# x2 and the attention's residual seeded in PSUM, gates in halves, tile 0 normalised on ScalarE

## The edit

- The residual: VectorE (at the fourth attention unit) instead of GpSimd adds the bias to it. TensorE writes each accumulator once with a product that marks it, ScalarE copies the residual over that, and the output projection's products all add to it. The statistics and the normalisation then read the accumulator.
- The gates of tile 0 and tile 1 are made in halves, between the turns and products of x1.
- Tile 0 of the group norm and of the second layer norm is normalised by ScalarE (`scale_rows`), from a scale and a bias that VectorE makes (`give_norm`); tile 1 stays on VectorE.
- The expert's input bank is marked once, ScalarE copies x2 into it for every expert (`seed_input`), and the product adds to it; VectorE's addition is gone. The flat router bank moves from bank 3 to bank 2 for this.
- At the start and in the loop of the experts the operations of ScalarE and VectorE have another order, and the shared expert's first output product is cut in two.

```diff
                 pool.wait_ge(wv_hi_ready, k + 1)
                 pool.tensor_tensor(Wv_lo[k][:, :], Wv[:, k * KV * DH:(k + 1) * KV * DH], Wv_hi[k][:, :], ALU.subtract
                                    ).then_inc(wv_lo_ready, 1)
-            pool.wait_ge(own_in, 32)
-            for i in range(TILES):
-                pool.tensor_tensor(tile(xo, i), tile(xo, i), bo[:, :], ALU.add).then_inc(xb_ready, 1)
...
+            def mark_acc(i):
+
+                pe.matmul(acc_bank[i][:, 0:D], x_hi[:, 0:P], x_hi[:, 0:D], start=True, stop=True).then_inc(acc_marked, 1)
+
...
-                if n == KV:
-                    pe.wait_ge(exp_ready, UNITS - 1)
+                if j == 0:
+                    pe.wait_ge(acc_seeded, i + 1)
...
                     of_w = Wo_hi[head * 2 // H][:, head % (H // 2) * D:(head % (H // 2) + 1) * D], Wo_lo[:, head * D:(head + 1) * D]
-                    mm = product(acc_bank[i][:, 0:D], parts(OT_hi[n % 2], OT_lo[n % 2], h * P, P), of_w,
-                                 head == 0, head == H - 1)
+                    of_o = parts(OT_hi[n % 2], OT_lo[n % 2], h * P, P)
+                    for o, w in ((0, 0), (0, 1), (1, 0)):
+                        mm = pe.matmul(acc_bank[i][:, 0:D], of_o[o], of_w[w], start=False, stop=True, skip_group_check=True)
                 mm.then_inc(wo_done, 1)
...
                 part = u - UNITS // 2
+                if part == 0:
+                    pe.wait_ge(gram_out, 1)
+                    mark_acc(0)
                 if part >= 0:
                     values(part)
                 if 1 <= part < KV - 1:
                     out_project(part - 1)
+                if part == KV - 1:
+                    pe.wait_ge(exp_ready, UNITS - 1)
+                    mark_acc(1)
...
             cross_scores(0)
-            gates(0)
+            gates(0, (0,))
             turn_x1(1)
+            gates(0, (1,))
             cross_queries(1)
+            gates(1, (0,))
             cross_scores(1)
-            gates(1, (0,))
...
             beta_out(0)
             residual_out(1)
-            beta_out(1, (0,))
             for i in range(TILES):
-                pe.wait_ge(yn_ready, i + 1)
+                if i:
+                    beta_out(1, (0,))
+                pe.wait_ge((norm_done, yn_ready)[i], 1)
                 for k in range(DK):
                     mm = pe.transpose(y_turn_bank[i][:, k * P:(k + 1) * P], Yn[:, i * D + k * P:i * D + (k + 1) * P],
                                       ident[:, :])
...
-            keep_busy(o2_bank[1], 5)
+            pe.wait_ge(first_split, 2)
+            pe.matmul(xe_bank[:, :], w_hi[0][:, 0:P], w_hi[0][:, 0:512], start=True, stop=True)
+            keep_busy(o2_bank[1], 4)
             for i in range(TILES):
-                pe.wait_ge(x_ready, TILES + i + 1)
+                if i:
+                    pe.wait_ge(x_ready, TILES + 1)
+                else:
+                    pe.wait_ge(norm_done, 2)
                 for k in range(DK):
                     mm = pe.transpose(x2_turn_bank[i][:, k * P:(k + 1) * P], x2[:, i * D + k * P:i * D + (k + 1) * P],
                                       ident[:, :])
...
-            def shared_out(t):
-                for n in range(SI):
+            def shared_out(t, blocks=range(SI)):
+                for n in blocks:
                     if t == 0:
+                        if n == 0:
+                            pe.wait_ge(shares_ready, 1)
                         pe.wait_ge(sinner_ready, n + 1)
                     mm = pe.matmul(shared_out_bank[:, t * D:(t + 1) * D], shared_inner[n][:, t * P:(t + 1) * P],
                                    route_w[:, SD_AT + n * D:SD_AT + (n + 1) * D], start=n == 0, stop=n == SI - 1)
-                mm.then_inc(share_y, 1)
+                if blocks[-1] == SI - 1:
+                    mm.then_inc(share_y, 1)
...
             def expert_inputs(f):
                 g, e = f // HALF_E, f % HALF_E
-                if f:
-                    pe.wait_ge(xe_lo_ready, f)
-                else:
-                    keep_busy(shared_out_bank, 2)
-                    pe.wait_ge(shares_ready, 1)
+                pe.wait_ge(xe_seeded, f + 1)
                 if e == 0:
                     pe.wait_ge(mu_hi_ready, g + 1)
                     pe.wait_ge(mu_split, 4 * g + 4)
...
                 for k in range(DK):
                     at = e * D + k * P
                     mm = pe.matmul(xe_bank[:, k * TOK:(k + 1) * TOK], mu[g][0:SK, at:at + P], soft_stack[g],
-                                   start=True, stop=True)
+                                   start=False, stop=True, skip_group_check=True)
                 mm.then_inc(xe_ready, 1)
...
             expert_inputs(0)
-            shared_out(0)
+            shared_out(0, (0,))
             low_rank(0)
+            shared_out(0, (1, 2))
             expert_inputs(1)
             shared_out(1)
...
+            def seed_acc(i):
+                act.wait_ge(xb_ready, TILES)
+                act.wait_ge(acc_marked, i + 1)
+                act.activation(acc_bank[i][:, 0:D], tile(xo, i), ACT.Copy).then_inc(acc_seeded, 1)
+
             def values_hi(n):
...
                 part = u - UNITS // 2
+                if part == 0:
+                    seed_acc(0)
                 if part >= 0:
...
             values_hi(KV)
+            seed_acc(1)
             values_hi(KV + 1)
...
                 ins.then_inc(beta_gates, 1)
+            def scale_rows(n, use, dst, src):
+                act.wait_ge(norm_given, use + 1)
+                act.activation(dst, src, ACT.Identity, bias=less[:, use:use + 1], scale=rstd[n][:, 0:1]).then_inc(norm_done, 1)
+
             deviations(3, TILES, range(TILES))
-            deviations(1, 2 * TILES, range(TILES))
+            scale_rows(3, 0, tile(Yn, 0), o2_bank[0][:, 0:D])
+            deviations(1, 2 * TILES, (0,))
+            scale_rows(1, 1, tile(x2, 0), out_bank[0][:, 0:D])
+            deviations(1, 2 * TILES, (1,))
...
+
+            def seed_input(f):
+                if f:
+                    act.wait_ge(xe_lo_ready, f)
+                else:
+                    act.wait_ge(out_ready, TILES)
+                    act.wait_ge(x2_turned, 1)
+                    act.wait_ge(x2T_act, 1)
+                    act.wait_ge(x2T_dve, 1)
+                act.activation(xe_bank[:, :], x2T[:, :], ACT.Copy).then_inc(xe_seeded, 1)
+
+            seed_input(0)
...
             def input_hi(f):
-                act.wait_ge(xe_out, f + 1)
+                act.wait_ge(xe_ready, f + 1)
                 if f == 0:
                     act.wait_ge(op_ready, TILES)
                 act.activation(xe_hi[f % 2], xe_bank[:, :], ACT.Copy).then_inc(xe_hi_ready, 1)
...
+            input_hi(0)
             stack_part(1)
-            input_hi(0)
+            seed_input(1)
             low_part(0)
             for f in range(F):
                 more = f < F - 2
+                if f + 1 < F:
+                    input_hi(f + 1)
                 if f:
                     inner_part(f - 1, 2)
                 if more:
                     weights_hi(f + 2, 0)
-                if f + 1 < F:
-                    input_hi(f + 1)
+                    seed_input(f + 2)
...
+
+            def give_norm(n, order, use):
+
+                dve.wait_ge(std_ready, order + 1)
+                dve.reciprocal(rstd[n][:, 0:1], std[n][:, 0:1]).then_inc(rstd_ready, 1)
+                dve.wait_ge(rstd_ready, order + 1)
+                dve.tensor_scalar(less[:, use:use + 1], mv[n][:, 0:1], rstd[n][:, 0:1], -1.0, ALU.mult, ALU.mult
+                                  ).then_inc(norm_given, 1)
...
             def residual1(i):
                 dve.wait_ge(wo_done, (i + 1) * KV)
-                dve.wait_ge(xb_ready, TILES)
-                dve.tensor_tensor(tile(x1, i), acc_bank[i][:, 0:D], tile(xo, i), ALU.add).then_inc(r_ready, 1)
-                dve.wait_ge(r_ready, i + 1)
-                statistics(0, 0, i, tile(x1, i))
+                statistics(0, 0, i, acc_bank[i][:, 0:D])
             def norm1(i):
-                normalise(0, 0, i, tile(x1, i), tile(x1, i)).then_inc(x_ready, 1)
+                normalise(0, 0, i, tile(x1, i), acc_bank[i][:, 0:D]).then_inc(x_ready, 1)
...
                     out_weights_lo(u - 2)
+                if u == 3:
+                    dve.wait_ge(own_in, 32)
+                    for i in range(TILES):
+                        dve.tensor_tensor(tile(xo, i), tile(xo, i), bo[:, :], ALU.add).then_inc(xb_ready, 1)
...
-            for i in range(TILES):
-                normalise(3, TILES, i, tile(Yn, i), o2_bank[i][:, 0:D]).then_inc(yn_ready, 1)
+            give_norm(3, TILES, 0)
+            normalise(3, TILES, 1, tile(Yn, 1), o2_bank[1][:, 0:D]).then_inc(yn_ready, 1)
...
             for i in range(TILES):
                 dve.wait_ge(out_ready, i + 1)
                 statistics(1, 2 * TILES, i, out_bank[i][:, 0:D])
```

(68 more changed lines are left out.)

## The computation

```python
# 1: self-attention, 16 query heads of 128 on 4 key/value heads
x1 = layernorm(x + softmax(Q @ K.T * scale) @ V @ Wo + bo)
# 2: retention against a context, 2 heads of 128, summed over the batch
masked = scores * decay
A = maximum(abs(masked.sum(axis=0)), 1.0)
Y = (O - O.mean(-1)) / sqrt(O.var(-1) + 1e-3) * gamma + beta      # O = A @ V
x2 = layernorm(x1 + (relu(x1 @ wg) * Y) @ wo)
# 3: mixture of 8 experts, all of them run on all tokens, and a shared expert
scores = softmax(x2 @ gate_weight.T);  flat = top 6 of 64, others 0
soft = softmax(where(flat == 0, -1e9, flat), -1)                   # (token, expert, 8)
xe = x2 + soft[:, f] @ mask_up[f].T
y += share[f] * fused(silu(fused(xe, gate)) * fused(xe, up), down)  # fused: matrix + low rank
out = layernorm(x2 + y + shared_expert(x2))
```

## Where the time went without the edit

| | |
|---|---|
| runs, us | 180.35, 181.81, 198.19 (median 181.81) |
| the profiled execution's own time | 179.91 us |
| its span on the slowest core | 178.1 us (all cores 177.3 to 178.1) |
| granted TensorE clock | 0.993 to 0.999 |
| busy TensorE, VectorE | 167.8 us (94%), 121.0 us (68%) |
| busy ScalarE, GpSimd | 101.1 us (57%), 94.6 us (53%) |
| chain that ended last | TensorE 89%, VectorE 7%, ScalarE 1% |

### One profiled run, no edit

One profiled execution on the slowest core, in us unless ns is written; L12 is line 12 of the kernel. 1 busy time (PEld: TensorE's weight loads), 2 busy tenths in 40 slices (PEclk: granted clock), 3 DMA queues, 4 the chain that ended last, 5 costly groups with the idle time before them and its releaser, 6 DMA issues.

```text
span 178.1 us, 3439 instructions; the slowest of 8 cores (177.3 to 178.1 us)
## 1 busy us (share of the span) xinstructions
PE 167.8 (94%) x1218; PEld 150.1 (84%) x1218; DVE 121.0 (68%) x281; ACT 101.1 (57%) x274; POOL 94.6 (53%) x87
## 2 busy tenths in 40 slices
PE   7999999999999999999979979989899999999980
PEld 7988998999997777899956767869799999999960
DVE  0148666366697887752426755766799999999674
ACT  4057658399886767354135151624977767856341
POOL 0036005085897458900006999995689889882000
PEclk9999999999999999999999999999999999999999
DMA  5799999988960000391599898013923991000001
GB/s 146 205 242 293 207 363 328 330 283 227 337 267 7 0 0 0 132 294 70 199 125 350 257 334 306 10 52 113 260 65 83 272 267 75 4 0 0 6 0 61
DMA packets 9442, 29.25 MB, mean 164 GB/s; under 512 B 2128, under 2 KB 4176, under 8 KB 7888
## 3 DMA queue, kind: packets, MB, share of 16 engines
q1 hardware_dynamic: 9424, 29.03, 54.4%
HBM read 28.69 MB, written 0.33 MB: 163 GB/s over the span
## 4 chain that ended last, share of the span: by engine, by line
PE 89%; DVE 7%; issue 1%; ACT 1%; DVEq 0%
PE bank L516 19%; PE bank L518 17%; PE bank L517 17%; PE bank L580 8%; PE bank L554 4%; PE bank L534 4%; PE bank L626 4%; PE bank L800 3%; PE bank L591 2%; PE bank L809 1%; PE bank L705 1%; PE bank L694 1%; DVE stats L1176 1%; DVE x L1184 1%; PE bank L751 1%
## 5 line engine op out<-in xcount | busy, mean ns | idle before, releaser
L516 PE MATMUL bank<-yT_r,w_hi 128*128 128x256 f32 x64 | 18.6, 291 | 0.1
L517 PE MATMUL bank<-yT_r,w_hi 128*128 128x256 f32 x64 | 18.1, 283 | 0.0
L518 PE MATMUL bank<-yT_r,w_lo 128*128 128x256 f32 x64 | 18.1, 282 | 0.0
L509 POOL TENSOR_TENSOR w_lo<-qp,w_hi 128x512 fp32r<-128x512 f32 (+1 forms) x12 | 14.2, 1203 | 5.7 <-ACT w_hi L1128 5.7
L440 POOL TENSOR_TENSOR x_lo<-x_all,x_hi 128x512 fp32r<-128x512 f32 x8 | 10.3, 1288 | 11.4 <-ACT x_hi L960 11.4
L455 POOL TENSOR_TENSOR probs<-probs,share 128x512 f32<-128x512 f32 x8 | 8.3, 1040 | 14.7 <-DVE share L1229 14.7
L580 PE MATMUL bank<-xT,qp 128*128 128x128 f32 x128 | 15.7, 276 | 0.0
L580 PEld LDWEIGHTS bank<-xT,qp 128*128 128x128 f32 x128 | 15.0, 192 | 0.3 <-issue 0.2
L1209 DVE SCALAR_TENSOR_TENSOR QT_lo<-bank,bq,QT_hi 128x256 fp32r<-128x256 f32 x16 | 7.0, 479 | 10.0 <-ACT QT_hi L975 9.9
L516 PEld LDWEIGHTS bank<-yT_r,w_hi 128*128 128x128 f32 x64 | 12.2, 190 | 1.0 <-issue 1.0
L975 ACT ACTIVATE QT_hi<-bank,bq 128x256 fp32r<-128x256 f32 x16 | 6.7, 472 | 10.4 <-PE bank L534 6.9
(11 more groups left out here) (243 smaller groups left out, 586.5 us busy)
## 6 DMA issues: line engine op xcount, KB each, us to landing
qp<-in_expert_w SPq DMA_DIRECT2D x4, 1024.0 KB, 12.9
Wq<-in_expert_scale SPq DMA_DIRECT2D x8, 320.0 KB, 11.3
Wq<-in_Wq SPq DMA_DIRECT2D x8, 256.0 KB, 6.8
xT<-in_xT SPq DMA_DIRECT2D x4, 512.0 KB, 13.8
x_all<-in_x SPq DMA_DIRECT2D x4, 512.0 KB, 14.5
Wo<-in_Wo SPq DMA_DIRECT2D x1, 2048.0 KB, 16.7
ctxT<-in_ctxT SPq DMA_DIRECT2D x1, 2048.0 KB, 24.0
ctx_all<-in_ctx SPq DMA_DIRECT2D x1, 2048.0 KB, 9.9
```

What stands on the lines that cost most here:

```text
L509: pool.tensor_tensor(w_lo[f % SPLITS][:, first:last], w[:, first:last], w_hi[f % SPLITS][:, first:last], ALU.subtract).then_inc(w_lo_pool, 1)
L516: pe.matmul(out, w_parts[0], x_parts[0], start=start, stop=False)
L517: pe.matmul(out, w_parts[0], x_parts[1], start=False, stop=False)
L518: return pe.matmul(out, w_parts[1], x_parts[0], start=False, stop=stop)
```

## Forecast, written ahead of the run

The prediction took TensorE to set the end almost everywhere, with gains only in the serial stretches between. From 180.8 us, 0.4 + 0.6 (both norms) + 0.8 - 0.2 = 1.6 us gave 179.2 us, range 177.3 to 181.4.

## On the chip

Slower: a run takes 4.2% more time than it did.

| | before | after |
|---|---|---|
| executions, us | 179.82, 180.35, 181.81 | 187.58, 187.95, 188.66 |
| ratio after to before | | 1.0416, 95% interval 1.0373 to 1.0458 |
| the profiled execution | 179.91 us, span 178.1 us | 187.95 us, span 186.2 us |
| spans of the eight cores | 177.3 to 178.1 us | 183.6 to 186.2 us |

The change made the kernel 4.2% slower.

A forecast was written before the change was run, and what follows sets the result against it.

The forecast's parts named there:

- the step on the loop: Expert loop: TensorE is full, so moving VectorE's 0.69 us addition to a ScalarE copy only moves slack; nothing taken back.
- The rival: Expert loop: ScalarE's x2 copy delays the silu, TensorE waits 0.6 us in six turns, 184.5 us; over 2% slower 0.05.
- marking products: Two added TensorE products, estimated at 0.12 us each, counted as 0.2 us against the gains.
- The first and third terms: Residual and gates: half gates fill TensorE's copy waits, 0.4 us net; second norm: ScalarE scales in parallel, 0.4 us.
- the second: Group norm: ScalarE scales tile 0 in parallel, but behind its own root of tile 1; 0.2 us gain.
- The fourth term: Start of the experts: the 0.69 us addition leaves the path and one shared product moves behind the split; 0.8 us gain.

## Afterwards

### Why the prediction was wrong

Forecast were 179.2 us, in a range of 177.3 to 181.4; measured were 187.6 to 188.7 us, 4.2% slower than before. The step that failed is the one on the expert loop: that taking the addition off VectorE and giving ScalarE a copy "removes nothing from the path; it only moves slack", and that the loop would take nothing back. The loop took 1.33 us more in each turn, 6.3 us in all on core 1.

**The main cause.** The change also put VectorE's split of the next expert's input ahead of its low part of the down weights. VectorE then stands still 0.69 us a turn for ScalarE's high part and comes to the weights later, where a 1.28 us operation of GpSimd on SBUF goes first. The 640-column subtraction, which takes 0.81 us with GpSimd idle and took 1.11 us before, takes 2.25 us, and the whole turn, in which VectorE had 6.24 of 6.54 us busy, stretches from 6.54 to 7.87 us. With that GpSimd operation cut to 8 columns and nothing else changed, the turn was 6.64 us and the kernel 181.55 us instead of 187.95: 6.4 us of the loss. With one operation of ScalarE moved forward and GpSimd's all whole, VectorE comes to the subtraction while an earlier operation of GpSimd runs, as before the change, and the turn is 6.34 us. With the loop's part of the change undone the kernel took 179.76 and 180.75 us, as before. The windows of before had shown that VectorE had no slack to speak of in the loop, and I used them only to say that TensorE was full; a new order on an engine that is full can't be costed by what it adds and removes alone.

The Trainium skill, "SBUF — State Buffer", section "Who interferes with whom", says that a VectorE instruction with two SBUF inputs contends with a GpSimd instruction that reads SBUF, and one with at most one SBUF input, outside the modes that use both ports, does not. The trace agrees: where it meets GpSimd, the subtraction of weights ends 0.68 or 0.69 us behind a GpSimd operation each time, and the split, one operand of which is in PSUM, takes 0.68 or 0.69 us in the loop before and after. The Trainium skill, "SBUF — State Buffer", section "SBUF: two separate sides", says that of two such instructions the one that starts first gets the shared ports for the whole instruction. By the starts in the trace the measurement differs: VectorE's subtraction began at 154.51 us and GpSimd's 512-column operation at 154.80, and GpSimd's ran first, behind another of its own. When the same operation had 8 columns, VectorE's ran first from the same position. What decides between two that wait was not settled.

**The rival.** The way to slower that I named, ScalarE's copy ahead of the silu making the inner product late, at 184.5 us, has the right direction and the wrong mechanism. Its price was also added to the time without the forecast gain: 0.6 us in six turns are 3.6 us, which gives 182.8 us from 179.2 and 184.4 from 180.8. In one turn of the changed kernel both silus have ended at 155.60 us, and the inner product begins at 156.68 because VectorE is still in its weights. With the copy kept, behind the silus and with the old order of the loop, the kernel took 1.0089 of before.

**Ahead of the loop** I forecast 1.8 us of gain, less 0.2 for marking products. The two marking products can't be seen singly: the second accumulator is complete at 86.0 to 87.3 us on the cores of before and at 86.4 to 87.8 on those of the changed kernel. Between the same operations on core 1, before and after:

| stretch | forecast gain, us | before, us | after, us | gain, us |
|---|---|---|---|---|
| residual and gates (accumulator complete to the first statistics of the group norm) | 0.4 | 10.17 | 9.84 | 0.33 |
| group norm, to the first statistics of the second norm | 0.2 | 4.45 | 4.59 | -0.14 |
| second norm, to the router's maximum | 0.4 | 5.12 | 4.78 | 0.34 |
| first expert, from the turned softmax to the last shared product | 0.8 | 5.65 | 5.74 | -0.09 |

The first and third terms came out near their size; all four together gained 0.44 us instead of 1.8. In the second, ScalarE's scaling takes 0.56 us and the extra operation of VectorE 0.21 (estimate 0.15), and tile 0 comes no sooner to TensorE. The fourth term was mis-sized: the first low-rank product does start earlier, 2.98 us behind the softmax's copy instead of 3.76, but two of the shared expert's products that had filled this wait now stand behind it, so that TensorE's queue ends where it did. Moving work into or out of a wait of TensorE gains only what TensorE would have stood idle.

**The clock.** Not in the forecast at all. The change took out two filling products ahead of the first expert's input. On three of eight cores of the profiled execution the granted clock then fell to 0.50 for some three microseconds, which costs such a core about 1.5 us; they ended at 185.8 to 186.2 us, the slowest of the five others at 185.2. As the slowest core sets the time, the fall is some 1.0 us of the loss in that execution. It is not needed for the loss: another execution took 187.58 us, and the mean clock of its slowest core was 0.998, against 0.981 to 0.989 on the three cores. With the two products back no core fell, and the kernel took 186.3 us instead of 187.6 to 188.7. That their removal is the cause is likely but not shown: in four more kernels without them the clock fell on 2 of 28 cores only.

With both mended (the high part of the input taken earlier by ScalarE, the two products back) the changed kernel took 179.01 us in the one execution that counts, against 179.55 to 179.9 before. These 0.7 us are not the gain that was forecast: behind the last shared product core 1 takes 57.3 us there instead of 58.4, as a turn of the loop takes 6.34 us instead of 6.54. So the step on the loop is wrong the other way too: in a fitting order the loop gains.

### What to carry to other kernels

When a change reorders an engine that is nearly full, lay its new order against the operations of the engine with which it takes turns, and ask which of them it will meet. Here the subtraction began 1.38 instead of 0.59 us behind the start of GpSimd's 128x384 scaling, and that cost 1.2 us a turn. An operation that lasts longer than the same one where the other engine is idle (2.25 against 0.81 us) is a sign of such a meeting, and its end, not its start, tells with whom. And where filling products are removed, look at the granted clock of every core, since the slowest core sets the time.

### What the runs showed of the hardware that was not expected

Which of two operations goes first depends on more than their starts: VectorE's subtraction, begun during GpSimd's 64x256 scaling, ran behind GpSimd's next operation when this had 512 columns (2.25 us) and ahead of it when it had 8 (1.03 us, and the 8 columns took 0.78 us); begun during the 128x384 scaling, it ran ahead of the 64x256 one (1.11 us, the scaling 1.31 instead of 0.72). And the waits that the profile shows do not tell where the clock falls: from 100 us on TensorE has the same waits on cores 0, 1 and 7 of the changed kernel, to a tenth of a microsecond, yet the clock fell on core 0 and not on the other two.
